# Reordering a gated attention stage and splitting its head scalings between two engines

## The edit

The numbers of ORDER change for the statistics and the normalisation of a batch, for kv, for the second normalisation and for the sum; the addition of ln2b becomes a step of its own. The scale and shift of the linear heads (the odd ones) move to VectorE, those of the quadratic heads stay on ScalarE. The bias of v, before a high and a low part in row 0 of two matrices, now has its high part in row 0 and its low part in row 32 of one matrix, which is made at the start of the stage; each v bank has one bias matmul less per group of tokens. In out, the products with att come ahead of the one with kv.

```diff
-    t.bv_h, t.bv_l, t.ones = sb("bv_h", [P, HV], F32R), sb("bv_l", [P, HV], F32R), sb("ones", [P, P], F32R)
+    t.bv, t.bv_raw, t.ones = sb("bv", [P, HV], F32R), sb("bv_raw", [P, HV]), sb("ones", [P, P], F32R)
...
-                (a["gau_w"][:, 2 * P:6 * P], t.wvg_h[:], t.wvg_l[:]),
-                (a["gau_bv"], t.bv_h[:], t.bv_l[:])]
-    t.plain = [(a["gau_w"][:, 6 * P:8 * P], t.wo_t[:]), (a["gau_par"], t.par[:]), (a["gau_cols"], t.cols[:]),
+                (a["gau_w"][:, 2 * P:6 * P], t.wvg_h[:], t.wvg_l[:])]
+    t.plain = [(a["gau_bv"], t.bv_raw[:]), (a["gau_w"][:, 6 * P:8 * P], t.wo_t[:]), (a["gau_par"], t.par[:]), (a["gau_cols"], t.cols[:]),
...
         for b in range(B):
-            put(b - 0.40, "stats", b)
-            put(b - 0.38, "norm", b)
+            put(b - 0.72, "stats", b)
+            put(b - 0.71, "norm", b)
             for h in range(HALF):
                 put(b + 0.015 * h, "ln", b, h)
                 for w in range(2):
...
                 put(b + 1.40 + 0.06 * h, "y", b, h)
             for t in range(NB // 2):
                 put(b + 0.60 + 0.04 * t, "v", b, t)
-            put(b + 0.86, "kv", b)
+            put(b + 1.02, "kv", b)
             put(b + 1.48, "tail", b)
-            put(b + 1.73, "norm2", b)
-            put(b + 1.80, "sum", b)
+            put(b + 1.77, "norm2", b)
+            put(b + 1.88, "shift", b)
+            put(b + 1.90, "sum", b)
...
             def val(b, t2):
                 bank, full = fill(pe, "v", b, t2)
+                pe.wait_ge(bv_split, 2)
                 for i in range(2):
                     tok = slice((2 * t2 + i) * P, (2 * t2 + i + 1) * P)
                     to = bank[:, i * HV:(i + 1) * HV]
                     pe.matmul(to, x_h[:, tok], wv_h, start=True, stop=False)
                     pe.matmul(to, x_l[:, tok], wv_h, start=False, stop=False)
                     pe.matmul(to, x_h[:, tok], wv_l, start=False, stop=False)
-                    pe.matmul(to, ones[:], bv_h[:], start=False, stop=False)
-                    mm = pe.matmul(to, ones[:], bv_l[:], start=False, stop=True)
+                    mm = pe.matmul(to, ones[:], bv[:], start=False, stop=True)
                 mm.then_inc(full, 1)
...
             def out(b, c, h):
                 bank, full = fill(pe, "out", b, c, h)
+                pe.wait_ge(att_done, HALF * b + h + 1)
+                for t in range(TG):
+                    pe.matmul(bank[:, t * P:(t + 1) * P], v_tok[:, h * TG + t, c * P:(c + 1) * P],
+                              att[:, h, t * P:(t + 1) * P], start=t == 0, stop=False, skip_group_check=True)
                 pe.wait_ge(kv_out, b + 1)
-                pe.wait_ge(att_done, HALF * b + h + 1)
-                pe.matmul(bank, kv[:, c * P:(c + 1) * P], turned[:, 1, h * G:(h + 1) * G], start=True, stop=False,
-                          skip_group_check=True)
-                for t in range(TG):
-                    mm = pe.matmul(bank[:, t * P:(t + 1) * P], v_tok[:, h * TG + t, c * P:(c + 1) * P],
-                                   att[:, h, t * P:(t + 1) * P], start=False, stop=True, skip_group_check=True)
-                mm.then_inc(full, 1)
+                pe.matmul(bank, kv[:, c * P:(c + 1) * P], turned[:, 1, h * G:(h + 1) * G], start=False, stop=True,
+                          skip_group_check=True).then_inc(full, 1)
...
             def proj(b, w, h):
                 bank, empty = content(act, "proj", b, w, h)
-                if b + h > 0:
-                    act.wait_ge(head_done, turn_of(b, w, h, 0) - 2)
+                at_least(act, quad_scaled, 4 * b + 2 * h + w - 1)
+                at_least(act, lin_scaled, 4 * b + 2 * h + w - 1)
                 act.activation(act_s[:, w, :], bank, ACT.Silu, bias=bqk[:, w:w + 1]).then_inc(empty, 1)
                 drained(act, "proj", b, w, h)
-                for i in range(2):
-                    n = 2 * w + i
-                    at_least(act, turn_done, turn_of(b - 1, w, h, i) + 1)
-                    act.activation(head[:, h, n, :], act_s[:, w, :], ACT.Identity, bias=beta[:, n:n + 1],
-                                   scale=gamma[:, n:n + 1]).then_inc(head_done, 1)
+                n = 2 * w
+                at_least(act, turn_done, turn_of(b - 1, w, h, 0) + 1)
+                act.activation(head[:, h, n, :], act_s[:, w, :], ACT.Identity, bias=beta[:, n:n + 1],
+                               scale=gamma[:, n:n + 1]).then_inc(quad_scaled, 1)
...
+            act.activation(bv[:], bv_raw[:], ACT.Copy).then_inc(bv_split, 1)
...
+            def shift(b):
                 xs = k.x[:, b * S:(b + 1) * S].rearrange("p (t d) -> p t d", d=D)
-                pool.wait_ge(norm_done, b + 1)
                 pool.tensor_tensor(xs, xs, ln2b[:].unsqueeze(1).broadcast_to([P, NB, D]), ALU.add).then_inc(shifted, 1)
...
             def proj(b, w, h):
                 if b > 0 and w == 1:
                     drained(dve, "ktok", b - 1, h)
+                n = 2 * w + 1
+                drained(dve, "proj", b, w, h)
+                at_least(dve, turn_done, turn_of(b - 1, w, h, 1) + 1)
+                dve.tensor_scalar(head[:, h, n, :], act_s[:, w, :], gamma[:, n:n + 1], beta[:, n:n + 1], ALU.mult, ALU.add)\
+                   .then_inc(lin_scaled, 1)
                 for i in range(2):
-                    n, step = 2 * w + i, turn_of(b, w, h, i)
-                    dve.wait_ge(head_done, step + 1)
+                    n = 2 * w + i
+                    dve.wait_ge(lin_scaled if i else quad_scaled, 4 * b + 2 * h + w + 1)
                     dve.tensor_tensor(turned[:, n, h * G:(h + 1) * G], head[:, h, n, :], angle[:, w, h * G:(h + 1) * G],
                                       ALU.mult).then_inc(turn_done, 1)
...
             dve.tensor_tensor(bias[:], rel[:], k.const("outside"), ALU.add)
+            dve.wait_ge(bv_split, 1)
+            dve.tensor_tensor(bv[32:64, :], bv_raw[32:64, :], bv[32:64, :].bitcast(F32), ALU.subtract).then_inc(bv_split, 1)
...
-    bv[0] = get("L1_attn_bv")
+    bv[0], bv[32] = get("L1_attn_bv"), get("L1_attn_bv")
```

More of the change, by code:

```diff
@@ L1216, in sem @@
             return ctx.enter_context(nc.semaphore(f"gau_{name}"))
-        wqk_h, wqk_l, bv_h, bv_l, ones = own.wqk_h, own.wqk_l, own.bv_h, own.bv_l, own.ones
+        wqk_h, wqk_l, bv, bv_raw, ones = own.wqk_h, own.wqk_l, own.bv, own.bv_raw, own.ones
         wo_t, rel, angle = own.wo_t, own.rel, own.angle
@@ L1239, in phase_gated @@
         emptied = [sem(f"emptied{n}") for n in range(RING)]
-        stats_done, aggr_done, eps_done, rstd_done, norm_done = (sem(s) for s in
-            ("stats_done", "aggr_done", "eps_done", "rstd_done", "norm_done"))
-        x_h_done, x_l_done, head_done, turn_done = sem("x_h_done"), sem("x_l_done"), sem("head_done"), sem("turn_done")
+        moments, eps_done, rstd_done, norm_done = (sem(s) for s in ("moments", "eps_done", "rstd_done", "norm_done"))
+        bv_split = sem("bv_split")
+        x_h_done, x_l_done, turn_done = sem("x_h_done"), sem("x_l_done"), sem("turn_done")
+        quad_scaled, lin_scaled = sem("quad_scaled"), sem("lin_scaled")
         kv_done, kv_out, att_done = sem("kv_done"), sem("kv_out"), sem("att_done")
@@ L1433, in tail @@
                 pool.tensor_tensor(nshift2[:], nmean2[:], rstd2[:], ALU.mult).then_inc(rstd2_done, 1)
-            walk(dict(norm=norm, tail=tail))
+            walk(dict(norm=norm, tail=tail, shift=shift))
         @block.vector
@@ L1442, in stats @@
                     ins = dve.bn_stats(st[:, t, :], k.x[:, b * S + t * P:b * S + (t + 1) * P])
-                ins.then_inc(stats_done, 1)
-                dve.wait_ge(stats_done, b + 1)
+                ins.then_inc(moments, 1)
+                dve.wait_ge(moments, 2 * b + 1)
                 pause(dve, k)
@@ L1447, in stats @@
                     ins = dve.bn_aggr(mv[:, t, :], st[:, t, :])
-                ins.then_inc(aggr_done, 1)
-                dve.wait_ge(aggr_done, b + 1)
+                ins.then_inc(moments, 1)
+                dve.wait_ge(moments, 2 * b + 2)
                 dve.tensor_scalar(veps[:], mv[:, :, 1], 1.0 + EPS, EPS * EPS, ALU.mult, ALU.add).then_inc(eps_done, 1)
```

## What the kernel has to compute

```python
x = _ln(x, ln1_w, ln1_b)
qk = _silu(x @ Wqk.T + bqk)
v = _silu(x @ Wv.T + bv)
heads = qk[..., None, :] * gamma + beta
quad_q, lin_q, quad_k, lin_k = map(_rope, (heads[..., i, :] for i in range(4)))
...
attn = relu(einsum('bgid,bgjd->bgij', qq, qkk) / G + bias) ** 2
quad_out = einsum('bgij,bgje->bgie', attn, vg)
lin_kv = einsum('bgnd,bgne->bde', lk, vg) / n
lin_out = einsum('bgnd,bde->bgne', lq, lin_kv)
gate = _silu(x @ Wg.T + bg)
out = (gate * (quad_out + lin_out)) @ Wo.T + bo
return _ln(out, ln2_w, ln2_b)
```

## Baseline

| | |
|---|---|
| times of three runs, us | 1886.02, 1894.84, 1895.05 (median 1894.84) |
| profiled execution, its own time / span, us | 1888.06 / 1886.2 |
| granted TensorE clock, mean | 0.959 |
| busy over the span: PE, DVE, ACT, POOL | 88%, 68%, 55%, 41% |
| first instruction of the gated stage (gau_bias), us from the start | 1396.89 |
| last sum into x of the stage, us from the start | 1560.63 |

### Its profile

The page is one execution under the profiler, slowest core; times in us unless marked ns, Lnnn a source line. Parts: engine busy times, 40 slices in busy tenths (PEclk is TensorE's granted clock), DMA queues, the critical chain, the costliest instruction groups (busy, mean ns, idle before and its releaser), DMA issues. The chain is left out here.

```text
span 1886.2 us, 25944 instructions
## 1 busy us (share of the span) xinstructions
PE 1660.6 (88%) x8392; PEld 1159.0 (61%) x8392; DVE 1278.4 (68%) x3862; ACT 1028.4 (55%) x1734; POOL 769.6 (41%) x726
## 2 busy tenths in 40 slices
PE   3999679899898999895999789999969786999998
PEld 2777545455555555443777567777747664777776
DVE  4777567777777778743777567777645554766775
ACT  3665315565565566573666455555536534555554
POOL 3555501312311321111666546556552502555555
PEclk9999959999999999997999989999989997999999
DMA  4222111111111111100333231112100001121121
GB/s 135 95 94 90 47 32 32 19 23 21 22 28 24 22 30 19 24 6 28 114 120 115 68 113 54 46 46 85 51 0 1 1 1 45 66 81 52 57 71 37
DMA packets 58231, 95.03 MB, mean 50 GB/s; under 512 B 9312, under 2 KB 17120, under 8 KB 58096
## 3 DMA queue, kind: packets, MB, share of 16 engines
q1 hardware_dynamic: 55984, 91.07, 16.7%
q10 hardware_dynamic: 2112, 2.30, 0.4%
HBM read 76.76 MB, written 2.88 MB: 42 GB/s over the span
## 5 line engine op out<-in xcount | busy, mean ns | idle before, releaser
L923 ACT ACTIVATE att_probs<-banks 128x1024 f32<-128x1024 f32 (+3 forms) x384 | 306.2, 812 | 193.1 <-PE banks L834 191.0
L410 ACT ACTIVATE banks<-banks 128x512 f32<-128x512 f32 x384 | 223.8, 583 | 265.6 <-PE banks L323 261.1
L1048 DVE CUSTOM_DVE_ANT_0 banks<-banks,att_mask 128x128 f32<-128x128 f32 (+3 forms) x512 | 234.2, 523 | 69.5 <-PE banks L815 69.0
L815 PE MATMUL banks<-arena 128*128 128x512 f32 (+3 forms) x768 | 248.8, 405 | 28.1 <-DMA arena<-att_parts 15.7
L963 POOL TENSOR_SCALAR_AFFINE_SELECT att_probs<-att_probs 128x512 f32<-128x512 f32 x128 | 81.6, 637 | 418.7 <-ACT att_probs L923 418.7
L815 PEld LDWEIGHTS banks<-arena 128*128 128x128 f32 x768 | 132.7, 197 | 149.8 <-issue 90.3
L447 POOL TENSOR_TENSOR ffn1b_hid_l<-ffn1b_hid,ffn1b_hid_h 128x512 fp32r<-128x512 f32 x128 | 165.5, 1293 | 128.1 <-ACT ffn1b_hid_h L415 128.1
L447 POOL TENSOR_TENSOR ffn1a_hid_l<-ffn1a_hid,ffn1a_hid_h 128x512 fp32r<-128x512 f32 x128 | 165.9, 1296 | 123.2 <-ACT ffn1a_hid_h L415 123.2
L834 PE MATMUL banks<-arena 128*128 128x512 f32 (+3 forms) x768 | 204.2, 351 | 0.5 <-ACT att_probs L923 0.4
L1050 DVE TENSOR_REDUCE att_mx<-banks 128x1 f32<-128x512 f32 x256 | 162.1, 683 | 32.2 <-PE banks L815 32.0
L853 PE MATMUL banks<-att_probs,att_v_aug 128*32 128x512 f32 (+3 forms) x1536 | 165.5, 503 | 0.6 <-POOL att_probs L963 0.5
(11 more groups left out here) (386 smaller groups left out, 3763.9 us busy)
## 6 DMA issues: line engine op xcount, KB each, us to landing
ffn0a_share<-weight_rows SPq DMA_DIRECT2D x128, 128.0 KB, 3.0
ffn0b_share<-weight_rows SPq DMA_DIRECT2D x128, 128.0 KB, 3.0
ffn1a_share<-weight_rows SPq DMA_DIRECT2D x64, 256.0 KB, 4.1
ffn1b_share<-weight_rows SPq DMA_DIRECT2D x64, 256.0 KB, 4.0
arena<-att_parts SPq DMA_DIRECT2D x16, 384.0 KB
arena<-att_parts SPq DMA_DIRECT2D x128, 48.0 KB
w_raw<-in_ffn_w_dram SPq DMA_DIRECT2D x12, 256.0 KB, 3.1
out_dram<-x SPq DMA_DIRECT2D x8, 256.0 KB, 2.3
```

The lines of the kernel that those rows point to most:

```text
L410: act.activation(gate if c < NSCALED else sil[:], gate, ACT.Silu).then_inc(silu_done, 1)
L815: mm = pe.matmul(bank[:, at:at + width], q_st[:, n % 3, t * P:(t + 1) * P], k_pad[:, n % 2, j, c * G:c * G + width], start=True, stop=True ...
L923: act.activation(probs[:, unit % NPROB, 2 * pair:2 * pair + 2, 0:c], score_ps[:, pair, :, 0:c], ACT.Exp, scale=SCALE).then_inc(exped, 1)
L1048: ins = dve.tensor_tensor_reduce(now, now, mask[:, G - width:G], 1.0, -3e38, ALU.add, ALU.max, best)
```

## Measured

New time over old: 0.9847, so faster.

The changed kernel took 1861.21 us (median of 4 runs, 1859.85 to 1867.09) against 1891.94 us before (4 runs): a ratio of 0.9847, 95% interval 0.9812 to 0.9883, so 22 to 36 us faster. The forecast was 1879 us, range 1867 to 1887. Timed again beside the kernel before, the same changed kernel took 1867.9 us against 1891.11 us, ratio 0.9869 (0.9854 to 0.9884), 22 to 28 us faster. The direction was right; the gain was about 1.6 to 1.9 times the forecast 15.8 us.

What follows compares the result with a forecast made beforehand. The prediction took TensorE's own chain to bound the gated stage: 21.2 us removed less 6.5 us added, about 15 us off 1894.84 us, so 1880 us, and one less for the clock: 1879 us, range 1867 to 1887.

Steps and rivals of the forecast that it cites:

- The two waits: TensorE's waits in the gated stage for k_tok's copy (9.2 us) and later for xn (8.2 us): both taken away.
- The clock: TensorE in the gated stage: a shorter idle may give back some clock, for which 1 us was taken off.
- The deductions: Gated stage, time added: y's wait 3 us, the later kv copy 3 us, bv's copy and subtraction 0.5 us; 6.5 in all.
- The bias matmuls: TensorE's chain in the gated stage: 32 second bias matmuls at 0.12 us spacing go, 3.8 us off.
- The rival: Projections: VectorE and GpSimd slow each other, VectorE's chain sets the batch, 1899 us; no own chance, within 0.5% had 0.13.

## Looking back

### Why the prediction was right in its direction and too small in its size

**The main cause** of the measured gain is the new order of the steps. With it alone, heads and bias as before, the gated stage took 141.7 us, against 165.4 us before and 141.1 us (140.5 in a second profile) with the whole change; the kernel took 1866.9 us against 1890.22 us. It took away TensorE's three waits for the copy of k_tok behind the second normalisation (9.2 us), the three later waits for the normalised input xn (8.2 us), and two stretches of low clock behind such waits (4.6 us). These are 22.0 of the 23.7 us; 0.7 us of small issue waits went too, and about 1 us is not assigned. Which of the moves within the new order did what is read from the traces; no run takes them apart. The moved heads and the single bias matmul add at most about 1 us to it.

**The two waits went as forecast.** The prediction said that both go when k_tok is copied ahead of the second normalisation and the first normalisation of a batch is made while the batch before is projected. k_tok's wait went from 9.2 us to nothing, the later waits for xn from 8.2 to 1.3 us (0.5 us in a second profile). The rest stands in front of the second batch, and with the heads left on ScalarE it was not there.

**The clock was the first step mis-sized.** The prediction took 1 us off because TensorE would stand idle for less time and so keep more clock; it was worth 4.6 us. In the kernel before the granted clock stood at 0.50 from 1434 us to about 1439 us and again around 1536 us, each time right behind a wait of TensorE, with TensorE fully busy. With extra matmuls in these two waits and the waited-for work as late as ever, the clock stayed at 1.00 and the stage took 160.8 us instead of 165.4 us: 4.6 us. The figures ahead of the prediction had shown the first fall, as 0.83 in 1420 to 1440 us; a look at 2 us steps would have shown both. The Trainium skill, "TensorE: Matmul & The Clock Gate", section "What's actually happening", says of the clock that "the default state is throttled, and activity releases the throttle"; the extra matmuls agree with that: with them in the waits the clock was 1.00 there.

**The deductions were the second.** The prediction took off 3 us because VectorE, with more head work, would write y later, 3 us because ScalarE would then copy kv later, and 0.5 us for the split of bv. The wait for y went from 1.2 to 0.9 us, the kv wait was 1.9 us, the start's wait for xn grew by 0.7 us: 2.3 us in place of 6.5. Even of these, 1.3 us of the kv wait and the 0.7 us at the start were there with all heads on ScalarE and the single bias matmul, so they are not the price of the heads. The reason is in VectorE's steps. One projection was taken to cost three operations of 0.69 us, 2.1 us, as much as on ScalarE before. The scaling took 0.56 us and each operation starts before the one ahead has ended, so a step took 1.7 us (1440.01 to 1441.68 us), against 2.13 us before. The first rotation did start later, 3.5 us after the last product with the gate instead of 2.3, as statistics stand in front; from there to y it was 6.3 us instead of 7.7. So y came 9.8 us after that product, against 10.0 before. Of the 8.5 us by which the stage's gain of 24.3 us passed the forecast 15.8 us, the clock makes 3.6 us and the deductions 4.2 us.

**The bias matmuls were counted as gain, and were none.** The prediction took 32 times 0.12 us, 3.8 us, off the chain. Alone, that edit left the kernel at 1891.19 us against 1890.22 us (ratio 1.0002, 0.9988 to 1.0016), and from the second batch's kv products to the third's it was 34.42 us against 34.43 us. Added to the new order it gave 141.2 us of stage against 141.7 us: other waits grew by 3.0 us. TensorE stands close to the other engines' chains there, and work taken from it is waited out. This error ran against the two above and hid a part of them.

**The rival did not come.** It held that VectorE and GpSimd, both at work in the projections, slow each other until VectorE's chain sets the batch, for 1899 us. GpSimd was slower indeed: its piece of the normalisation took 1.06 us on average in the changed kernel and 0.94 us with the new order alone. For the first batch, where VectorE stands idle, it took 0.79 us in the changed kernel; for the third, single pieces took up to 1.73 us. One VectorE product for att took 2.13 us instead of 0.69 while GpSimd added ln2b, but 1.78 us with the new order alone: that comes with the order. Beyond the 1.3 us in front of the second batch this lies beside TensorE's chain, and the stage is no longer for it (141.1 against 141.2 us with the heads on ScalarE). The Trainium skill, "SBUF — State Buffer", section "Who interferes with whom", says that VectorE's tensor_scalar can enter a mode that takes the port pair shared with GpSimd, and that the other one then waits for the whole instruction. The slower pieces, 1.73 us beside 0.79, fit that; that this mode was taken is not shown.

**The heads' gain does not add to the order's.** With the heads alone moved, in the old order, the kernel took 1885.31 us, 6.4 us under before, as k_tok and y came earlier (2.5 and 1.2 us less waiting) and the last fall of the clock went, though a new one came behind the third batch's wait for xn. The new order takes these waits away by itself, so next to it the same move is worth nothing that was measured.

**Part of the first timing's gain lies outside the stage.** It had 29 us by the ratio, the second 24.8 us, for the same kernel, while the stage gave 24.3 and 24.9 us in the two profiles. Profiles of eight executions reach the gated stage at 1394.9 to 1403.8 us, though their kernels hardly differ up to there; what moves it is open.

### What to carry to other kernels

Before counting work removed from the busiest engine as time, ask what that engine waits for next: in an order with waits, 3.8 us of matmuls taken out gave nothing, and the reordering that took the waits out gave nearly everything. Edits that shorten the same wait do not add up: the heads alone gave 6.4 us, and nothing beside the new order. Price an idle of TensorE by its length and by the clock behind it, read from the trace in steps of 2 us, and ask whether TensorE waits again right behind it, for then the low clock can be free. To compare variants of one stage, take the stage's own bounds in the profile as well as whole times, which here moved by several microseconds in code that no variant touched.

### What the runs showed of the hardware that was not expected

- Extra matmuls in idle time made the kernel faster: 44 more in two waits, 4.2 us less in the whole time, because the granted clock stayed at 1.00 instead of 0.50. A fall in a third place of the same kernel cost nothing: 1.7 us more for the matmuls, 1.7 us less for the wait behind them.
- Less work can lower the clock: without the second bias matmul, with only the making of bv at the start changed beside it, the longest wait for k_tok grew from 3.1 to 3.8 us, and the clock fell to 0.50 around 1471 and 1505 us, where it had been 1.00.
- The length of the one wait did not decide it: of seven waits of 3.0 to 3.1 us in three profiles of the old order (the kernel before, the heads alone, the extra matmuls) the clock fell behind three, and it fell behind one of 2.3 us too.
- A scale and shift of 128x512 from two per-partition columns took 0.56 us on VectorE, against 0.68 us for its product of two tensors of that size and 0.82 us for the same scaling on ScalarE.
